# One exponential over both banks of a two-bank score ring, with scores computed in pairs

## The edit

Under scans ScalarE takes both banks of the ring in one instruction, 128x768, for each pair of scores. TensorE waits for both banks before the first score of a pair, and issues both scores of a pair one after the other; in a step the second score now stands ahead of the second half of the sum (before, behind it). The table of steps changes so that every step has two or four scores. The table is also used by the stretches of attention alone; their exponentials stay single.

```diff
-SCORES_AT = tuple(itertools.accumulate((0, 3, 2, 2, 3, 3, 3, 3, 2, 2, 3, 3, 3, 3, 2, 2, 3, 3, 4, 4, 4, 4, 4, 4, 3)))
+SCORES_AT = tuple(itertools.accumulate((0, 2, 2, 2, 4, 2, 4, 4, 2, 2, 4, 2, 4, 4, 2, 2, 4, 4, 2, 4, 4, 2, 4, 4, 2)))
...
                         if h == 0 and not (att_first and m < 2):
 
                             act.wait_ge(s["pv_done"], f * MB + (m - 1))
+                        if scan:
+                            if h % 2 == 0:
+                                act.wait_ge(s["s_done"], f * PIECES + (p + 2))
+                                two = probs_buf[:, ((m % 2) * HG + h) * PC:((m % 2) * HG + h + 2) * PC]
+                                act.activation(two.rearrange("p (a r) -> p a r", a=2), ps[:, 0:SCAN_RING, 0:PC],
+                                               ACT.Exp, scale=SCALE).then_inc(s["exp_done"], 2)
+                            continue
                         act.wait_ge(s["s_done"], f * PIECES + (p + 1))
                         act.activation(probs[(m % 2) * HG + h], bank(slots["score", p]), ACT.Exp, scale=SCALE)\
                             .then_inc(s["exp_done"], 1)
...
                 def free(item):
 
+                    if scan:
+                        p = item[1]
+                        if p % 2 == 0 and (p or prev):
+                            pe.wait_ge(s["exp_done"], f * PIECES + p)
+                        return
                     if before[item] is None:
...
-                    for p in now[0:1]:
+                    for p in now[0:2]:
                         score(p)
                     if scan and t % SPT != 1:
                         sum_part(t, 1)
-                    for p in now[1:2]:
-                        score(p)
                     if att and t == 0 and prev:
                         values(prev_hg, f - 1, MB - 1, False)
```

## What the kernel has to compute

```python
# scans: 4 directions x 192 channels x 16 states over L = 2304 positions
def step(h, xs_t):
    d_t, u_t, B_t, C_t = xs_t
    dA = jnp.exp(d_t[..., None] * A)
    h = h * dA + (d_t * u_t)[..., None] * B_t[:, :, None, :]
    y = jnp.einsum('bkdn,bkn->bkd', h, C_t)
    return (h, y)
...
# attention: 8 heads of 12 channels, n = 2304
q = q / jnp.maximum(jnp.linalg.norm(q, axis=-1, keepdims=True), EPS)
k = k / jnp.maximum(jnp.linalg.norm(k, axis=-1, keepdims=True), EPS)
attn = jax.nn.softmax(jnp.einsum('bhnd,bhmd->bhnm', q, k) * SCALE, axis=-1)
out = jnp.einsum('bhnm,bhmd->bhnd', attn, v)
```

## Where the time went without the edit

| | |
|---|---|
| time, median of 3 | 9201.98 us (9201.19 to 9205.59) |
| the profiled execution, its own time | 9193.47 us |
| its span in the profile | 9191.7 us |
| PE (TensorE matmul) busy | 7611.5 us, 83% |
| DVE (VectorE) busy | 7254.7 us, 79% |
| ACT (ScalarE) busy | 6384.3 us, 69% |
| POOL (GpSimd) busy | 6092.4 us, 66% |
| mean granted TensorE clock | 0.859 of full |

### Its profile

How to read it: one execution, slowest core, us unless ns; L and a number is a source line. 1 busy time by engine, 2 the same in 40 slices (tenths; PEclk the granted TensorE clock), 3 DMA queues, 4 the chain that set the end, 5 groups by cost and what they waited for, 6 DMA issues and landing times.

```text
span 9191.7 us, 177150 instructions
## 1 busy us (share of the span) xinstructions
PE 7611.5 (83%) x54736; PEld 2486.6 (27%) x54736; DVE 7254.7 (79%) x6545; ACT 6384.3 (69%) x11832; POOL 6092.4 (66%) x4450
## 2 busy tenths in 40 slices
PE   5687678888898988888799888988889985888678
PEld 2232232222322232222322223222322221222222
DVE  1899869996799958998599967999589977999610
ACT  2344358785787857887588857888478865888488
POOL 0788638884688837887388846888378864887300
PEclk7555579997899988999799988999889986999689
DMA  2566626664466636666266644666366653665210
GB/s 83 185 201 206 192 81 211 208 207 128 149 214 210 199 88 201 205 207 194 82 208 211 206 130 147 214 213 198 87 202 211 209 175 96 202 211 181 76 31 21
DMA packets 767151, 1534.78 MB, mean 167 GB/s; under 512 B 85304, under 2 KB 411428, under 8 KB 757232
## 3 DMA queue, kind: packets, MB, share of 16 engines
q1 hardware_dynamic: 761584, 1520.71, 51.1%
q10 hardware_dynamic: 4608, 2.36, 0.1%
HBM read 1270.29 MB, written 252.44 MB: 166 GB/s over the span
## 4 chain that ended last, share of the span: by engine, by line
DVE 29%; PE 25%; issue 24%; DMA 9%; ACT 5%; SPq 3%; POOL 3%; DVEq 1%; ACTq 0%; POOLq 0%
DVE ps L1569 9%; DVE job_buf L1590 7%; DVE rings L1590 6%; PE ps L1950 4%; PE ps L2014 4%; PE ps L1884 3%; PE ps L1938 3%; DMA job_u<-u_scratch 3%; ACT probs_buf L1298 2%; DVE ps L1555 2%; DMA hc_buf<-y_scratch 2%; PE ps L2163 1%; PE ps L2162 1%; POOL hc_buf L1061 1%; PE ps L2193 1%
## 5 line engine op out<-in xcount | busy, mean ns | idle before, releaser
L1298 ACT ACTIVATE probs_buf<-ps 128x384 f32<-128x384 f32 x6912 | 3070.5, 491 | 776.1 <-PE ps L2014 733.4
L1061 POOL TENSOR_TENSOR hc_buf<-rings,rep 128x768 f32<-128x768 f32 x1152 | 2093.9, 1818 | 881.8 <-DVE rings L1590 876.8
L1061 POOL TENSOR_TENSOR hc_buf<-job_buf,rep 128x768 f32<-128x768 f32 x1152 | 2094.6, 1818 | 487.1 <-DVE job_buf L1590 441.0
L2014 PE MATMUL ps<-qp_buf,kp_buf 108*128 108x384 bf16 x6912 | 2122.4, 342 | 271.9 <-ACT probs_buf L1298 136.7
L1569 DVE TENSOR_TENSOR ps<-ps,rep 128x768 f32<-128x768 f32 x2304 | 2173.2, 943 | 169.5 <-PE ps L1926 168.5
L1938 PE MATMUL ps<-hc_buf,sum_states 128*32 128x144 f32 x24576 | 1480.8, 325 | 117.7 <-ACT job_buf L1139 50.5
L1950 PE MATMUL ps<-probs_buf,v_buf 128*13 128x384 f32 x13824 | 1523.3, 514 | 28.3 <-ACT probs_buf L1298 20.4
L1590 DVE TENSOR_TENSOR_SCAN job_buf<-rings,ps 128x768 f32<-128x768 f32 x768 | 1369.6, 1783 | 79.5 <-ACT rings L1285 25.4
L1925 PE MATMUL ps<-st_buf,pick_channel 96*128 96x512 bf16 x2304 | 977.2, 424 | 489.0 <-DVE rings L1590 196.9
L2014 PEld LDWEIGHTS ps<-qp_buf,kp_buf 108*128 108x128 bf16 x6912 | 606.7, 97 | 2397.5 <-ACT probs_buf L1298 1706.1
L1285 ACT ACTIVATE st_buf<-st_buf,a_cols 128x768 f32<-128x768 f32 x1152 | 1076.0, 935 | 242.1 <-DMA st_buf<-delta_scratch 240.9
(11 more groups left out here) (196 smaller groups left out, 7893.3 us busy)
## 6 DMA issues: line engine op xcount, KB each, us to landing
st_buf<-delta_scratch SPq DMA_DIRECT2D x1152, 384.0 KB
rings<-delta_scratch SPq DMA_DIRECT2D x1152, 384.0 KB
part_scratch<-job_buf SPq DMA_DIRECT2D x1152, 72.0 KB, 3.5
st_buf<-part_scratch SPq DMA_DIRECT2D x192, 432.0 KB, 7.8
rep<-xd_scratch SPq DMA_DIRECT2D x192, 384.0 KB
job_u<-u_scratch SPq DMA_DIRECT2D x192, 192.0 KB
delta_scratch<-job_buf SPq DMA_DIRECT2D x192, 192.0 KB, 6.9
qp_buf<-qk_scratch SPq DMA_DIRECT2D x864, 36.0 KB
```

The costliest lines, as they stand in the source:

```text
L1061: pool.tensor_tensor(hc[tile % 2][:, chunk(kk, v)], h_ring[t % 2], rep_third(1, kk, v), ALU.mult).then_inc(s["hc_ready"], 1)
L1298: act.activation(probs[(m % 2) * HG + h], bank(slots["score", p]), ACT.Exp, scale=SCALE)\
L2014: pe.matmul(bank(slots["score", p]), k_parts[:, h, m * 128:(m + 1) * 128], q_ring[:, (kk * NS + q) % 2, h, :], start=True, stop=True).then ...
```

## Expected

The prediction took VectorE to set the pace, with little of ScalarE's saving on the path and the alternation even. 84 stretches at 0.4 us less, about 35 us, gave 9166 us, range 9040 to 9290.

## On the chip

The edit cost 0.93% of the run time.

The kernel takes 9296.06 us after the change (median; 9278.28 to 9309.11) against 9201.58 us before in the same session: a ratio of 1.0093, 95% interval 1.0077 to 1.0108. It is slower by 94.5 us.

A forecast was written before the change was run, and what follows sets the result against it.

The forecast's parts named there:

- That VectorE sets the pace, and that ScalarE's saving would bring little: Mid-scan, VectorE is busy 95.91 of 100 us, ScalarE 83.40; at best perhaps 100 us of VectorE's broadcast waits is recoverable.
- The saving of 0.17 us a pair, 520 us in all: ScalarE under scans: one exponential of about 809 ns replaces 2 x 491 ns, 36 pairs in each of 84 stretches.
- That alternation costs no more than the gaps before: ScalarE in steps of four: twelve gaps of perhaps 0.7 us a stretch, 8.4 us against about 8 before, even.
- That a stretch would gain 0.4 us because the six heavy steps in a row at its end go away: End of a stretch: removing six heavy steps should help the next one's first steps; 84 stretches at 0.4 us less.
- The rival, 0.1 us lost in each of 1008 steps of four, 9300 us: Steps of four: alternation delays TensorE's broadcasts, 0.1 us in each of 1008 steps, making 9300 us; slower given 0.35.

## Looking back

### Why the prediction was wrong

**The main cause.** The kernel became slower because TensorE and ScalarE must take turns at the two-bank ring. One exponential over both banks can start only when both scores are there, and TensorE can fill neither bank before it is done. With these waits, and two single exponentials in place of the wide one, the kernel took 1.0090 of the time before (1.0074 to 1.0107); with the same table, the same order of scores and the same single exponentials, but each waiting for its own bank, 1.0019 (1.0007 to 1.0030). The kernel after the change took 1.0093. The waits are about 0.7%, or 65 us; the remaining 0.2%, about 20 us, is the new table in the twelve stretches that run attention alone. Most of the 65 us lies in the first attention stretch of each of seven images, where 18 steps in a row have four scores: 81.57 us each with the common waits and 75.75 with own waits, 41 us in all in one profiled execution of each.

What a turn costs is seen in a step with four scores in the first attention stretch of an image, after the change, by the timeline:

```profile
3557.33 0.38 PE L1932 MATMUL ps<-st_buf,pick_channel 96*128 96x512 bf16 x1
...
3558.45 0.50 PE L2026 MATMUL ps<-qp_buf,kp_buf 108*128 108x384 bf16 x2 [0.25 <-ACT probs_buf L1301]
...
3559.12 0.80 ACT L1301 ACTIVATE probs_buf<-ps 128x768 f32<-128x768 f32 x1
...
3559.41 0.31 DVE L1609 COPY y_acc<-ps 128x144 f32<-128x144 f32 x1 [0.58 <-PE ps L1945]
...
3559.98 0.50 PE L2026 MATMUL ps<-qp_buf,kp_buf 108*128 108x384 bf16 x2
...
3560.32 0.38 PE L1932 MATMUL ps<-st_buf,pick_channel 96*128 96x512 bf16 x1
3560.53 0.27 PE L1933 MATMUL ps<-st_buf,pick_channel 96*128 96x256 bf16 x1
3560.57 0.81 ACT L1301 ACTIVATE probs_buf<-ps 128x768 f32<-128x768 f32 x1 [0.65 <-PE ps L2026]
```

A pair of scores starts at 3559.98, its exponential at 3560.57, 0.59 us later, and takes 0.81 us; about 0.06 us after its end TensorE may start the next pair. That makes 1.46 us a turn, 2.92 us for the two turns of such a step, and the broadcasts of two steps stand 2.99 us apart. VectorE's own pace is 2.78 us (8.35 us for three steps). Here TensorE is the slower one, and VectorE waits 0.58 us for a sum. Before, the loop closed over one bank at a time, and the broadcasts of two such steps stood 2.71 us apart:

```profile
3539.13 0.38 PE L1925 MATMUL ps<-st_buf,pick_channel 96*128 96x512 bf16 x1
...
3541.84 0.38 PE L1925 MATMUL ps<-st_buf,pick_channel 96*128 96x512 bf16 x1
```

Three steps took 8.35 us before; after, 8.96 at best. In ordinary stretches a step of two scores follows at most two of four. All scans of images 1 to 7 outside the first stretches and the steps around the long projection described below changed by 2.5 us together, so nothing was lost there.

**That VectorE sets the pace, and that ScalarE's saving would bring little:** right. ScalarE was busy 255 us less, and with single exponentials and own waits in the first attention stretch of each image, two scores in step 16, and the old table in the attention alone, the wide exponentials stayed everywhere else and the kernel took 0.9991 of the time before (0.9981 to 1.0001).

**The saving of 0.17 us a pair, 520 us in all:** the duration was right, 808 ns against the 809 estimated, but the term was mis-sized by a factor of two. Busy time fell by 255 us over 3024 pairs, 0.084 us a pair. The prediction took two single exponentials as 2 x 491 ns, but two in a row overlap. The timeline before shows it:

```profile
3092.90 0.87 ACT L1298 ACTIVATE probs_buf<-ps 128x384 f32<-128x384 f32 x2
```

Two take 0.87 us together, not 2 x 0.49. The Trainium skill, "ScalarE: Activation LUTs", section "What ACT_TABLE_LOAD costs", states that an ACTIVATE with immediate scale and bias takes 186 ns + 0.833 ns a column, and ACTIVATEs in a row overlap by about 93 ns. An estimate from that page would be 826 ns for the wide one and 93 ns saved a pair; the trace is near it, with 808 and 84 ns.

**That alternation costs no more than the gaps before:** this is the step that failed. The prediction counted ScalarE's idle time between the two pairs of a step of four scores, twelve such gaps a stretch at 0.7 us, or 8.4 us against 8 us before, and called it even. Those gaps came as it said, 0.67 us on average. But it put at nothing the idle time ahead of the other pairs. Outside the first attention stretches ScalarE also waited 0.27 us for the first pair of a step of four, 252 us in all, and 94 us for the pairs of steps with two. That made 12.6 us of gaps a stretch against 8.0. Over the run its idle time ahead of exponentials rose from 776.1 to 1208.6 us. And this average wasn't what cost the time: under the scans time was lost only where TensorE had no light step behind a heavy one, or a long projection in it. The first attention stretch of each image ignores the table and has four scores in each of its last 18 steps; seven such stretches went from 76.74 to 80.96 us, 29.5 us in all. With own waits and single exponentials put back there alone they took 77.00 us. The prediction counted them like the others, with twelve steps of four instead of 18.

**That a stretch would gain 0.4 us because the six heavy steps in a row at its end go away:** not seen. The prediction gave no row for the 0.4 us. All scans of images 1 to 7 outside the first stretches and steps 14 to 17 around the long projection changed by 2.5 us together.

**The rival, 0.1 us lost in each of 1008 steps of four, 9300 us:** its mechanism and its total were near, 9296 us, but it wasn't spread so. The loss sat in 7 first stretches, in the 36 stretches where step 16 also holds a projection, and in the twelve stretches of attention alone.

**What wasn't considered: step 16.** In 36 stretches TensorE also computes, in step 16, a projection for the next image (the odd projection). Steps 14 to 17 there took 45.9 us more than VectorE's pace before and 94.8 us after. Part of this is the execution: a kernel that differed from the one after only in the stretches of attention alone had 72.5 us. But the waits have a part too. With own waits and the new table the figure was 38.9 us, and 54.6 with the new order as well; with the pair's waits and four scores in step 16 it was 67.1 to 94.8 in four kernels. Two scores in step 16 and four in step 17 brought it to 24.7. Here the granted clock has a part as well. Windows of one such step, after the change (busy time of PE, PEld, DVE, ACT, POOL; then the clock):

```profile
3616.00:3620.00 4.00, 3.11 (x35) 0.85 (x24) 3.87 (x5) 3.32 (x6) 3.46 (x4) 1.00 0.72 240
3620.00:3622.00 2.00, 1.54 (x3) 0.48 (x3) 2.00 (x3) 1.38 (x2) 1.94 (x3) 0.66 0.52 208
3622.00:3624.00 2.00, 2.00 (x4) 0.52 (x4) 1.87 (x2) 0.00 (x0) 2.00 (x2) 0.50 0.51 201
3624.00:3626.00 2.00, 2.00 (x11) 0.35 (x11) 0.60 (x1) 0.81 (x1) 1.45 (x2) 0.50 0.52 207
```

and the same step before:

```profile
3597.00:3599.00 2.00, 1.52 (x4) 0.59 (x4) 2.00 (x3) 1.02 (x2) 1.94 (x3) 1.00 0.54 205
3599.00:3601.00 2.00, 2.00 (x14) 0.45 (x13) 1.87 (x2) 1.15 (x3) 2.00 (x2) 1.00 0.51 167
```

After, TensorE stood still for parts of the 4 us ahead (3.11 busy of 4.00), then the clock fell from 2.4 to 1.2 GHz, and TensorE took 5.8 us from the start of the projection to the next broadcast instead of 3.05; VectorE waited 2.53 us for its broadcast:

```profile
3627.13 0.97 DVE L1576 TENSOR_TENSOR ps<-ps,rep 128x768 f32<-128x768 f32 x1 [2.53 <-PE ps L1933]
```

Over the 36 steps the low clock met the projection 13 times after (4.4 us over pace each) and 5 times before (3.8 us); at the full clock it was 1.6 and 0.9 us. So the steps also grew where the clock was full. In the scans of images 1 to 7 the time at the low clock was nearly the same, 722 us after and 713 before: there was hardly more of it, it fell elsewhere. The Trainium skill says in "TensorE: Matmul & The Clock Gate", Part 1, that the clock has two states and is set by how busy TensorE has recently been. The stretch above agrees so far, with levels of 1.00 and 0.50 and a fall after idle time. These are single profiled executions: with the pair's waits and two single exponentials the low clock met 7 of 36, and the time was still 1.0090. So whether the waits make the clock fall there, or it fell there by chance in that execution, is open. That four scores in step 16 do no harm while each waits for its own bank is shown by the 38.9 us with the new table alone.

**What wasn't considered: the table in the attention alone.** Twelve stretches use it without a scan, and went from 32.47 to 34.20 us each (from one tile's copy to the next); with the old table put back there they took 32.47 us. The change of table is the cause, about 21 us. Why it is slower was not tried apart and isn't shown. The timeline fits this reading: a step issues two scores, then the values of the block before, then the other two, and under the new table the block before ends exactly with the previous step, so the values wait for its last exponential and ScalarE runs dry:

```profile
9112.38 1.64 ACT L1305 ACTIVATE probs_buf<-ps 128x384 f32<-128x384 f32 x4 [0.43 <-PE ps L2026]
9113.30 0.13 PEld L1957 LDWEIGHTS ps<-probs_buf,v_buf 128*13 128x13 f32 x8 [0.86 <-ACT probs_buf L1305]
...
9114.45 1.64 ACT L1305 ACTIVATE probs_buf<-ps 128x384 f32<-128x384 f32 x4 [0.43 <-PE ps L2026]
```

Four exponentials take 2.07 us there. Before, 40 in a row ran in 16.81 us, 1.68 us for four:

```profile
9000.45 16.81 ACT L1298 ACTIVATE probs_buf<-ps 128x384 f32<-128x384 f32 x40 [0.43 <-PE ps L2014]
```

### What to carry to other kernels

An instruction that covers the whole of a two-deep ring turns double buffering into turn-taking. Before widening it, work out the closed loop (first score to exponential, exponential, release), times the turns in the heaviest step, and compare with the pace of the bounding engine. Here that was 2 x 1.46 us against 2.78 us, and time was lost wherever such steps stood in a row; the idle time averaged over the run said nothing of it. The Trainium skill's "PSUM — Partial Sum Buffer" advises, in "Summary: rules for kernel authors", to read one bank while matmuls run into another, with semaphores that guard by bank. In these runs a guard by bank (1.0019) was faster than one over both banks (1.0090), with the same instructions.

When a table of work per step is changed, look up every stage that reads it, and every stage that ignores it: here the stretches of attention alone, which read it without need, lost 21 us, and the first stretches, which ignore it, 29.5 us. And a saving counts in the time from start to start of neighbours, not in durations.

### What the runs showed of the hardware beside this

The granted clock can cost by its place and not only by its length. With 722 us at the low level in the scans after the change and 713 before, it met the long projection of step 16 in 13 of 36 cases after and in 5 before, at some 3 us more each time than at the full clock. This compares one profiled execution of each kernel; others with the pair's waits and four scores in step 16 had 6 to 10 of 36.
